# A block of linear attention and quantised FFN: other turns at both ends, the last chunk in halves, a new order

**Profile.** One profiled execution on the slowest core, in us unless ns is written; L12 is line 12 of the kernel. 1 busy time (PEld: TensorE's weight loads), 2 busy tenths in 40 slices (PEclk: granted clock), 3 DMA queues, 4 the chain that ended last, 5 costly groups with the idle time before them and its releaser, 6 DMA issues.

```text
span 285.6 us, 3556 instructions
## 1 busy us (share of the span) xinstructions
PE 245.0 (86%) x1156; PEld 143.7 (50%) x1156; DVE 242.0 (85%) x505; ACT 146.4 (51%) x238; POOL 154.8 (54%) x113
## 2 busy tenths in 40 slices
PE   6798897899999999999999999999999989276460
PEld 5544564564565546564656455645664456131230
DVE  1299699599999999999999999999999999848622
ACT  0662317465648564847484747475648554208002
POOL 1055154567628763876377647673676377627501
PEclk9999599999999999999999999999999999759666
DMA  6910020206320662066205720483055302530542
GB/s 165 364 60 3 0 55 21 39 0 147 73 39 0 157 138 40 0 147 147 39 0 117 161 56 1 72 187 73 0 54 134 72 1 40 146 73 0 110 110 73
DMA packets 55793, 22.26 MB, mean 78 GB/s; under 512 B 45280, under 2 KB 55520, under 8 KB 55776
## 3 DMA queue, kind: packets, MB, share of 16 engines
q1 hardware_dynamic: 54144, 21.77, 33.8%
q10 hardware_dynamic: 1632, 0.27, 0.6%
HBM read 7.35 MB, written 4.19 MB: 40 GB/s over the span
## 4 chain that ended last, share of the span: by engine, by line
DVE 52%; PE 24%; POOL 8%; DMA 8%; issue 4%; ACT 2%; SPq 1%; ACTq 0%; POOLq 0%; DVEq 0%
DVE vbank L788 10%; PE abank L1030 9%; DVE vbank L766 6%; PE dbank L1082 6%; DVE hq L703 6%; POOL num L352 4%; DMA h<-in_L_ffn_w_fc_dram 4%; DVE kvsum L744 3%; DMA xqT<-xq 3%; DVE r L760 3%; DVE vbank L778 3%; DVE r L800 3%; POOL rstd L357 2%; PE bbank L1041 2%; DVE y L756 2%
## 5 line engine op out<-in xcount | busy, mean ns | idle before, releaser
L1030 PE MATMUL abank<-xT,WqkvT 128*128 128x512 f32 x176 | 83.5, 610 | 5.7 <-DVE kf L727 4.0
L372 POOL TENSOR_TENSOR h_round<-h,h_inv 128x1024 f16<-128x1024 f32 x32 | 69.1, 2158 | 17.3 <-DVE h_inv L698 15.5
L504 ACT ACTIVATE h<-hbank 128x512 f32<-128x512 f32 x64 | 36.8, 600 | 65.2 <-PE hbank L1073 65.0
L1030 PEld LDWEIGHTS abank<-xT,WqkvT 128*128 128x128 f32 x176 | 31.6, 193 | 37.8 <-issue 23.8
L1082 PE MATMUL dbank<-w_prT,hT 128*128 128x256 bf16 x256 | 38.1, 299 | 7.9 <-DMA hT<-hq 7.8
L348 POOL TENSOR_TENSOR qk<-qf,ksum 128x512 f32<-128x512 f32 x16 | 22.6, 1413 | 31.0 <-DVE ksum L739 18.6
L788 DVE TENSOR_REDUCE vbank<-h 128x32 f32<-128x1024 f32 x32 | 38.9, 1214 | 0.5 <-ACT h L504 0.5
L1073 PE MATMUL hbank<-w_fcT,xqT 128*128 128x512 bf16 x128 | 38.3, 381 | 0.0
L498 ACT ACTIVATE expz<-abank,zbias_neg 128x512 f32<-128x512 f32 x30 | 20.6, 687 | 32.0 <-PE abank L1030 31.6
L357 POOL TENSOR_TENSOR rstd<-vareps,minus_half 128x4 f32<-128x4 f32 x16 | 16.1, 1008 | 36.2 <-DVE vareps L774 36.2
L1082 PEld LDWEIGHTS dbank<-w_prT,hT 128*128 128x128 bf16 x256 | 26.7, 106 | 17.4 <-DMA hT<-hq 9.5
(11 more groups left out here) (91 smaller groups left out, 347.9 us busy)
## 6 DMA issues: line engine op xcount, KB each, us to landing
x_sb<-in_L_attn_x_dram SPq DMA_DIRECT2D x8, 512.0 KB, 4.8
out_dram<-o_sb SPq DMA_DIRECT2D x7, 512.0 KB, 3.2
h<-in_L_ffn_w_fc_dram SPq DMA_DIRECT2D x1, 1024.0 KB, 10.3
h<-in_L_ffn_w_proj_dram SPq DMA_DIRECT2D x1, 1024.0 KB, 11.5
Wqkv_sb<-in_L_attn_Wqkv_dram SPq DMA_DIRECT2D x1, 512.0 KB, 6.6
hT<-hq SPq DMA_TRANSPOSE x32, 3.0
out_dram<-o_sb SPq DMA_DIRECT2D x4, 128.0 KB, 1.7
Wqkv_sb<-in_L_attn_Wqkv_dram SPq DMA_DIRECT2D x1, 256.0 KB, 7.0
```

Of the source, the lines that this page charges most:

```text
L372: nc.gpsimd.tensor_tensor(h_round[:, t % 2].rearrange("p (g j) -> p g j", j=BLOCK_K), h[:, t].rearrange("p (g j) -> p g j", j=BLOCK_K), h_ ...
L504: nc.scalar.activation(h[:, t, half * HALF:(half + 1) * HALF], hbank[half][:, :], ACT.Gelu).then_inc(s_h, 1)
L1030: last = nc.tensor.matmul(ps[:, :], WqkvT[:, k, e * P:(e + 1) * P], xT[:, k], start=(k == 0), stop=(k == CC - 1))
```

**Old kernel.**

- median of three runs: 286.66 us (284.94 to 287.47)
- profiled execution, its own time: 287.42 us
- its span in the profile: 285.6 us
- busy: TensorE, VectorE, ScalarE, GpSimd: 245.0, 242.0, 146.4, 154.8 us
- chain that ended last: VectorE, TensorE, GpSimd, DMA: 52%, 24%, 8%, 8%

**Computes.**

```python
def attn(x):                       # x: (2, 2048, 256) f32, 16 heads of 16
    q, k, v = split(x @ Wqkv.T + bqkv)
    q, k = elu(q * scale) + 1, elu(k * scale) + 1
    den = clip(sum_d(q * cumsum_t(k)), 1e-3)
    return (q * cumsum_t(k * v) / den) @ Wproj.T + bproj
def lowprec(x, w, b):              # both rounded to 3 bits of mantissa in blocks of 32
    return block_quant(x) @ block_quant(w).T + b
def ffn(x):                        # 256 -> 1024 -> 256
    return lowprec(gelu(lowprec(x, w_fc, b_fc)), w_proj, b_proj)
x = layernorm(x + attn(x))
out = layernorm(x + ffn(x))
```

**Patch.** Six things. At the start, `x` is turned first, then k's weights, then q's, from a load of their own each; ScalarE's table is loaded by an early dummy activation; the biases are split ahead of w_fc's exponents. The first chunk's `xq`, the last chunk's `xq` (in halves) and the last chunk's four `hq` are turned on TensorE and copied by ScalarE, not turned by DMA. The last chunk's LayerNorms, x exponents and x rounding go in two halves of two tiles. The orders of the engines' programs are changed in several places, in the repeated step too.

```diff
 # SyncE
-            sp.dma_start(Wqkv_sb[:, 0:4], Wqkv_d[:, 0:4]).then_inc(s_wqk, 16)
+            sp.dma_start(Wqkv_sb[:, 2:4], Wqkv_d[:, 2:4]).then_inc(s_wk, 16)
+            sp.dma_start(Wqkv_sb[:, 0:2], Wqkv_d[:, 0:2]).then_inc(s_wq_in, 16)
...
 # ScalarE
+            def load_table():
+                act.wait_ge(s_half, 1)
+                nc.scalar.activation(table[:, :], minus_half[:, :], ACT.Exp).then_inc(s_table, 1)
...
+            def copy_xqT_first(n):
+                act.wait_ge(s_xqT_ps, 1)
+                nc.scalar.copy(xqT[:, :, :, :].rearrange("p t c n -> p (t c n)").bitcast(U32), hbank[0][:, :].bitcast(U32)).then_inc(s_xqT, 16)
...
+            def copy_hT(n, t):
+                slot = (4 * n + t) % HT
+                act.wait_ge(s_hT_ps, t + 1)
+                wait(act, s_down, 4 * n + t + 1 - HT)
+                nc.scalar.copy(hT[:, slot].rearrange("p c n -> p (c n)").bitcast(U32), abank[t % 2][:, :].bitcast(U32)).then_inc(s_hT[slot], 16)
...
-            copy_wqkT(0, abank[0])
-            copy_wqkT(1, abank[1])
+            load_table()
             copy_xT(0, 0, abank[0])
-            copy_wvT()
+            copy_wqkT(0, hbank[0])
             copy_xT(0, 1, abank[1])
+            copy_wqkT(1, hbank[1])
             copy_wprojT()
             activate(0, 1, 0, abank[0])
+            copy_wvT()
...
             gelu(7, 2, 1)
-            norm_2(6)
             gelu(7, 3, 0)
             gelu(7, 3, 1)
-            norm_2_last(7)
+            copy_hT(7, 0)
+            norm_2(6)
+            copy_hT(7, 1)
+            copy_hT(7, 2)
+            copy_hT(7, 3)
+            norm_2_half(7, 0)
+            norm_2_half(7, 1)
...
 # VectorE: start
+            split_biases()
             w_exponents(0)
-            split_biases()
             feature(0, 1, 0, abank[0])
...
 # VectorE: the repeated step
+                n = s + 2
+                feature(n, 0, 1, abank[0])
                 n = s
                 residual_2(n, n % 2, 2)
                 n = s + 2
-                feature(n, 0, 1, abank[0])
                 sum_k(n, n % 2, 1)
                 multiply_kv(n, 1, abank[1])
                 n = s
                 residual_2(n, n % 2, 3)
+                n = s + 2
+                sum_kv(n, n % 2, 1)
+                n = s
                 mean_var_2(n)
                 n = s + 2
                 denominator(n)
-                sum_kv(n, n % 2, 1)
...
 # VectorE: end
             residual_1(7, 1, 1)
-            mean_var_1(7)
-            residual_2(6, 0, 0)
             h_exponents(6, 3)
             quantise_h(6, 2)
+            mean_var_1_half(7, 0)
+            mean_var_1_half(7, 1)
+            residual_2(6, 0, 0)
+            quantise_h(6, 3)
             residual_2(6, 0, 1)
-            x_exponents(7, 1)
-            quantise_h(6, 3)
-            quantise_x(7)
+            x_exponents_half(7, 1, 0)
             residual_2(6, 0, 2)
+            x_exponents_half(7, 1, 1)
+            quantise_x_half(7, 0)
             residual_2(6, 0, 3)
             mean_var_2(6)
+            quantise_x_half(7, 1)
             h_exponents(7, 0)
             h_exponents(7, 1)
+            quantise_h(7, 0)
             h_exponents(7, 2)
-            quantise_h(7, 0)
             h_exponents(7, 3)
             quantise_h(7, 1)
             quantise_h(7, 2)
+            dve.wait_ge(s_o, 7)
             residual_2(7, 1, 0)
+            residual_2(7, 1, 1)
             quantise_h(7, 3)
-            residual_2(7, 1, 1)
+            mean_var_2_half(7, 0)
             residual_2(7, 1, 2)
             residual_2(7, 1, 3)
-            mean_var_2(7)
+            mean_var_2_half(7, 1)
...
 # TensorE
+            def transpose_hq(n, t):
+                pe.wait_ge(s_hq, 4 * n + t + 1)
+                ps = abank[t % 2][:, :].bitcast(BF16)
+                for c in range(HC):
+                    last = nc.tensor.transpose(ps[:, c * P:(c + 1) * P], hq[:, t, c * P:(c + 1) * P], ident16[:, :])
+                last.then_inc(s_hT_ps, 1)
...
             down(6, 3)
+            transpose_xq_half(7, 0)
             up(7, 0, 0)
             up(7, 0, 1)
             pe.wait_ge(s_h, 57)
             up(7, 1, 0)
+            transpose_xq_half(7, 1)
...
-            pe.wait_ge(s_r2, 28)
+            transpose_hq(7, 0)
             down(7, 0)
+            transpose_hq(7, 1)
+            transpose_hq(7, 2)
             pe.wait_ge(s_r2, 29)
             down(7, 1)
             pe.wait_ge(s_r2, 30)
             down(7, 2)
+            transpose_hq(7, 3)
             pe.wait_ge(s_r2, 31)
             down(7, 3)
```

More of the change, by code:

```diff
@@ L70, in block_kernel @@
     HT = 3
+    ALL = slice(0, TILES)
+    PAIR = (slice(0, 2), slice(2, 4))
     assert BATCH == 2 and CC == 2 and E == 6 and HALF == 512 and TOK == 512
@@ L91, in block_kernel @@
         minus_half = sb("minus_half", [P, TILES])
+        table = sb("table", [P, TILES])
         Wqkv_sb = sb("Wqkv_sb", [P, E, C])
@@ L280, in store, with store_half @@
                 sp.dma_start(out_d[n % 2, n // 2], o_sb[:, :, :]).then_inc(s_out, 16)
-            def store_last(n):
-                for t in range(TILES):
+            def store_half(n, g):
+                for t in (2 * g, 2 * g + 1):
                     sp.wait_ge(s_o_last, t + 1)
                     sp.dma_start(out_d[n % 2, n // 2, :, t], o_sb[:, t]).then_inc(s_out, 16)
-                sp.wait_ge(s_out, 16 * (CHUNKS - 1 + TILES))
+                if g == 1:
+                    sp.wait_ge(s_out, 16 * (CHUNKS - 1 + TILES))
             load_bias_rows()
             load(2)
-            turn_xq(0)
             turn_hq(0, 0)
+            load(3)
             turn_hq(0, 1)
-            load(3)
             turn_hq(0, 2)
             turn_hq(0, 3)
-            turn_xq(1)
             def step(s):
                 n = s + 1
+                turn_xq(n)
                 turn_hq(n, 0)
                 turn_hq(n, 1)
-                n = s
-                store(n)
+                turn_hq(n, 2)
                 n = s + 4
@@ L324, in _ @@
             turn_hq(6, 1)
-            store(5)
             turn_hq(6, 2)
             turn_hq(6, 3)
[L328 to L332, removed]
+            store(5)
             store(6)
-            store_last(7)
+            store_half(7, 0)
+            store_half(7, 1)
         @block.gpsimd
@@ L352, in q_times_kvsum, with scale_shift, round_tiles, round_x @@
                 nc.gpsimd.tensor_tensor(num[:, c], qf[:, c], kvsum[:, b, c], ALU.mult).then_inc(s_num, 1)
[L354 to L365, removed]
+            def scale_shift(done, ts, vareps, rstd, negmean, shift, s_ve, s_rs, s_sh):
+                wait(pool, s_ve, done)
+                nc.gpsimd.tensor_tensor(rstd[:, ts], vareps[:, ts], minus_half[:, ts], ALU.pow).then_inc(s_rs, 1)
+                wait(pool, s_rs, done)
+                nc.gpsimd.tensor_tensor(shift[:, ts], negmean[:, ts], rstd[:, ts], ALU.mult).then_inc(s_sh, 1)
+            def round_tiles(done, b, ts):
+                groups = (ts.stop - ts.start) * XB
+                wait(pool, s_xinv, done)
+                nc.gpsimd.tensor_tensor(x_round[:, ts.start * C:ts.stop * C].rearrange("p (g j) -> p g j", j=BLOCK_K),
+                                        x1[:, b, ts].rearrange("p t (g j) -> p (t g) j", j=BLOCK_K),
+                                        x_inv[:, ts.start * XB:ts.stop * XB].unsqueeze(2).broadcast_to([P, groups, BLOCK_K]),
                                         ALU.mult).then_inc(s_xround, 1)
+            def round_x(n, b):
+                round_tiles(n + 1, b, ALL)
+            def round_x_half(n, b, g):
+                round_tiles(n + g + 1, b, PAIR[g])
             def round_h(S, t):
@@ L408, in _ @@
             round_h(0, 2)
+            round_h(0, 3)
+            scale_shift_1(1)
+            q_times_ksum(2, 0, 0)
             def step(s):
[L411 to L416, removed]
                 n = s + 1
@@ L429, in step @@
                 round_h(n, 2)
+                n = s + 2
+                scale_shift_1(n)
+                n = s + 1
+                round_h(n, 3)
+                n = s + 3
+                q_times_ksum(n, n % 2, 0)
             for s in range(STEPS):
                 step(s)
-            scale_shift_1(5)
-            round_h(4, 3)
-            q_times_ksum(6, 0, 0)
             round_x(5, 1)
             q_times_ksum(6, 0, 1)
-            scale_shift_2(4)
             q_times_kvsum(6, 0, 0)
             q_times_kvsum(6, 0, 1)
+            scale_shift_2(4)
             round_h(5, 0)
@@ L455, in _ @@
             round_h(6, 2)
-            scale_shift_1(7)
             round_h(6, 3)
-            round_x(7, 1)
+            scale_shift_1_half(7, 0)
+            scale_shift_1_half(7, 1)
+            round_x_half(7, 1, 0)
+            round_x_half(7, 1, 1)
             scale_shift_2(6)
@@ L463, in _ @@
             round_h(7, 3)
-            scale_shift_2(7)
+            scale_shift_2_half(7, 0)
+            scale_shift_2_half(7, 1)
```

(150 more changed lines are left out.)

97 lines of the change are left out of this document (50 added, 47 removed).

**After the run.** The kernel now needs 3.7% less time.

| | before | changed |
|---|---|---|
| median, measured side by side | 287.07 us (284.94 to 288.98) | 276.06 us (275.56 to 277.68) |
| ratio, 95% interval | | 0.963 (0.955 to 0.971) |
| profiled execution, its span | 285.6 us | 273.3 us |
| busy: TensorE, VectorE | 245.0, 242.0 us | 240.0, 238.9 us |

What follows compares the result with a forecast made beforehand. VectorE was taken to set the middle steps' pace, TensorE close behind, and chains of single waits to bound the ends. Terms 4 + 2.5 + 3 + 1.5 + 2 = 13 us gave 274.5 us, between 269 and 281.

Steps and rivals of the forecast that it cites:

- the two ends: Start and end of the kernel, where chains of single waits bound it; the gains were claimed to lie there.
- The start, 4 us by splitting the biases ahead of w_fc's exponents: Before VectorE's first feature: the split fills time waiting for w_fc; the feature starts at about 16 us, not 19.89; 4 us.
- Turning x first, k's weights from a load of their own, the early table: At the start: k's projection and the activation table come earlier, helping the feature start at about 16 us; within the 4 us.
- The middle, 1.5 us by the sum of kv ahead of the denominator: Middle steps: the sum of kv covers part of the 4.8 us VectorE waited for the denominator; 1.5 us.
- 5.8 us of waits with a releaser: Between 50 and 240 us VectorE was said to wait only 5.8 us that have a releaser.
- 1 us for turning the first xq on TensorE: Counted with the middle: turning the first xq on TensorE gains 1 us.
- The end, 3 us for the last xq: Last chunk: xq in halves and on TensorE, against a 2.08 us LayerNorm and 3.03 us DMA turn; 3 us.
- behind tile 3's exponents: Last chunk: the mean and variance come late, now standing behind tile 3's exponents; no size given.
- 1.5 us for the last hq: Last chunk: hq turned on TensorE, against a 3.04 us wait for its turn; 1.5 us.
- low clock in the four down projections: At the end: single residuals, each waiting for a down projection at low clock, hold the chain afterwards.
- About 2 us for the last statistics in halves: At the end: halving the last statistics (1.43 us for four tiles) and the last normalisation takes about 2 us more.

**Why the prediction was right in the time and not in its parts.**

The kernel was forecast at 274.5 us, within 269 to 281, and took 276.06. The main cause of the gain is what was forecast: the two ends, where single waits follow each other, got shorter, by 6.7 us up to the first residual of the attention and by 7.9 us from the last chunk's to the end of the profiled executions. Between them 2.4 us were lost. Two causes stand out. With a small subtraction on VectorE put back behind the start of a long GpSimd instruction, and nothing else, the kernel took 283.2 us (7.2 more); with the last four `hq` turned by DMA again, and nothing else, it took 280.5 us (4.5 more). These prices do not simply add up: the first of the two moves alone, made in the kernel before, lowered the median by 1.9 us only (286.8 to 284.9).

- *The start, 4 us by splitting the biases ahead of w_fc's exponents.* The mechanism was right and the size too small. A subtraction of 12 columns took 3.47 us because GpSimd's rounding of w_fc (3.63 us) had started 0.2 us before it; moved ahead, it takes 0.17 us. The first feature starts 4.4 us earlier. The other 2.4 us had been overlooked: behind the late VectorE, TensorE waited too (it was busy for 2.98 us from 24 to 28 us), and its granted clock was 0.50 from 28 to 32 us before, so that a projection took 3.76 us (1.96 now); in the changed kernel the clock stays at 1.00 there. With the split alone put back late, the first residual starts at 38.25 us, as before, and the kernel takes 283.2 us, though 2.1 us of its profiled span come from a lower clock at the end; with transposes that nobody reads in TensorE's waits at the start the first residual is 2.0 us earlier and the kernel takes 280.7. The Trainium skill, SBUF — State Buffer, "Who interferes with whom", says that a VectorE instruction with two SBUF inputs contends with a GpSimd instruction that reads SBUF, that the one that issued first keeps the port for its whole instruction, and that an instruction with at most one SBUF input outside the two-port modes does not contend. By that rule, the trace agrees: the subtraction has two SBUF inputs and waited for the end of the rounding; the feature has one and one in PSUM, and took 0.74 us beside it.
- *Turning x first, k's weights from a load of their own, the early table: part of the same 4 us.* Alone they bring nothing: with the split late, all of them in place left the first residual where it was. They matter only after the split: moved early in the kernel before, the split gives 4.9 of the 6.7 us, and the first feature then waits 0.94 us for ScalarE. The remaining 1.9 us come only when the split and the other moves are together; the other moves were not tried one by one.
- *The middle, 1.5 us by the sum of kv ahead of the denominator.* This is the step that failed, and in sign. The wait for the denominators did go from the repeated steps, but the same new order rounds tile 0 of `hq` before tile 1's exponents, when GpSimd has not yet finished its part, and VectorE waits 0.6 us a step for it (3.0 us in five waits). A step takes 29.7 us where it took 29.3. With these two lines swapped back, it takes 29.25 us: no more than before, and no less. There VectorE no longer waits for the denominators (0.4 us a step before: 4.8 us less chunk 1's 2.3, in six waits), but waits for TensorE at two other places, 0.2 us each (0.9 us in five waits, twice). So the gain forecast for the step was nothing by itself, and the moved lines cost 0.5 us a step on top. The forecast had read one wait in VectorE's row and not asked what the moved lines behind it would meet. (Its 5.8 us of waits with a releaser were 5.6; 0.2 us had none.) The last step lost 1.1 us, of which most is the clock: it fell to 0.59 from 226 to 230 us in this execution, and the step took 30.1 us; in another kernel whose step is written the same, it stayed at 1.00 and the step took 29.3 us.
- *1 us for turning the first xq on TensorE.* Not seen at once: the lead is 6.74 us at chunk 0 and 6.75 at chunk 1. It is 7.11 at chunk 2, so these marks show 0.4 us at most; this turn was not put back alone.
- *The end, 3 us for the last xq.* The up projection starts 15.65 us after the last chunk's first residual, where it took 17.04: 1.4 us. The halves' chain is shorter, but it starts later, as forecast, behind tile 3's exponents. In VectorE's order the first half's exponents then stand behind a residual of the chunk before (245.13 us), which waited 1.60 us for a down projection of 1.91 us at half clock; that tile's projection had taken 1.04 us before.
- *1.5 us for the last hq.* Mis-sized: it is 3.9 us. From the end of the last exponents to the last residual's start there were 10.9 us (266.54 to 277.41), and there are 7.0 (260.26 to 267.23). The forecast assumed low clock in the four down projections, as before. They take 1.05 us now and took 1.7 to 1.9, as the transposes fill the gap in which TensorE had stood idle for 5.5 us. With these four turned by DMA again, all else as changed, the projections take 1.9 us and the kernel 280.5 us, 4.5 more. With unread transposes in TensorE's waits as well, three of four projections take 1.05 us, and the stretch is 1.7 us shorter; the other 3.3 us are the longer turn. Together these are 4.9 us, more than the 3.9: with the turns by DMA, the new order takes 11.9 us from the end of the last exponents to the last residual, 1.0 more than the kernel before, because the fourth rounding now stands behind the second residual and the fourth projection waits 0.71 us for its turn and took 1.89 us (1.68 before). The Trainium skill, VectorE: DVE Perf Modes, "The three transpose paths", gives 390 ns for a 128 by 128 bf16 turn on TensorE and 1309 ns by DMA. Here, for eight such tiles in one call, it is 0.62 us on TensorE and 0.59 us for ScalarE's copy, against 3.04 us by DMA from issue to landing: TensorE is the faster here too, and both take less per tile in such a call (0.08 and 0.38 us) than the Trainium skill gives for one.
- *About 2 us for the last statistics in halves.* From the last residual's start to the end there were 8.2 us and there are 6.1: 2.1 us.

The sum came out near because misses cancel. Too little was forecast for the start (by 2.7 us), for the last hq (2.4) and for small gaps around the last exponents (0.5, in no term); too much for the middle (4.2: 1.5 forecast, 2.7 lost after chunk 2), for the last xq (1.6) and for the first (0.6). The medians differ by 11.0 us, the profiled spans by 12.3.

Open is what makes TensorE's clock fall in single steps of the middle, and in the last down projections, in one execution and not in another. The halves of the last chunk's LayerNorms were not taken out on their own.

**What to carry to other kernels.**

Small VectorE instructions with two SBUF inputs belong ahead of a long GpSimd instruction, or in a wait, and not behind its start; look for short operations with a long duration in the timeline. In a chain of single waits at a kernel's end, a turn on TensorE can be worth more than its own latency, as it also fills a gap behind which the clock stood at half (1.65 of 4.9 us here). It does not hold the clock in every execution: in two kernels with the same end the projection behind the second turn took 1.89 and 1.52 us, and not 1.05. Where an engine is about 95% busy in a repeated step, taking away one wait brings nothing if the new order makes another: read all engines' waits for the moved lines, in us a step.

**What the runs showed of the hardware that was not expected.**

A 12-column subtraction took 3.47 us, until GpSimd's instruction beside it had ended, in the kernel before and again with the split put back late (3.47 us). TensorE's granted clock fell not only at the ends but, in single executions, in the middle as well: to 0.50 from 226 to 228 us in the changed kernel, after TensorE had been busy for 3.3 of the 4 us from 220 to 224 us and all the time from 224 to 226 us; in four of the other kernels, among them the one with the two lines swapped back, it stayed at 1.00 there. That fall cost the step about 0.8 us (30.1 against 29.3 us). With the subtraction late, twenty-one unread transposes in two waits held the clock at 1.00 until 28 us where it had been 0.81 without them, but it was 0.70 from 28 to 32 us all the same (0.50 without them).
